# A straight-line CIN kernel with reordered first loads and pair sums as one unsplit float32 matmul

### What does this kernel compute?

```python
def _cin_layer(X0, Xi, W, b):            # H = 128
    Wr = W.reshape(H, F0_, Fi)
    return jnp.einsum('hjk,bjd,bkd->bhd', Wr, X0, Xi) + b[None, :, None]
X0 = embedded_features                   # (1024, 39, 16)
Xi = X0
res = []
for W, b in Ws:                          # three layers
    Xi = _cin_layer(X0, Xi, W, b)
    res.append(Xi.sum(axis=2))
return jnp.concatenate(res, axis=1)      # (1024, 384)
```

### What does the change do?

The hardware loop becomes a straight program over 128 tiles, on every engine; with it go the layer 2 of the empty group, the padded 33rd step and two empty pair sums. The pair sums become one float32 matmul of the unsplit `x2` with an unsplit diagonal; so `round_x2` and `round_xn` leave ScalarE, `low_xn` leaves VectorE, `low_x2` leaves GpSimd, and the eight loads that fill a diagonal come from DRAM. A step's products come from one array `x_all`, loaded by one transfer per step. At the start, `w0` and the biases move to ScalarE's queue, step 1's load goes ahead of seven of the ten `w1` chunks, and `w2` is loaded after step 0's products are summed.

```diff
+            def load_x(g, start, stop, done):
+                sp.dma_start(xa[g % 2][:, start:stop, :], x_all[g, :, start:stop, :]).then_inc(done, 16)
+
+            def load_xn(g):
+                sp.dma_start(xn[g % 2][:, :, :], x_row[g * P:g * P + P, :, :]).then_inc(s_xn[g % 2], 16)
+
+            def place_diag(g):
+                for b in range(TILE_B):
+                    rows = slice(b * EMB, (b + 1) * EMB)
+                    sp.dma_start(diag[g % 2][rows, :, b, :],
+                                 x_row[g * P + b * EMB:g * P + (b + 1) * EMB, :, :]).then_inc(s_diag[g % 2], 16)
+
+            for q in range(3):
+                load_x(0, FIRST_SLOTS[q], FIRST_SLOTS[q + 1], s_first[q])
+            load_xn(0)
             w1_v = w1.rearrange("k (j h) -> k j h", h=HID)
             for q in range(CHUNKS):
                 sp.dma_start(w1_f[:, fields_of(q), :], w1_v[:, fields_of(q), :]).then_inc(s_w1[q], 16)
+                if q == 2:
+                    load_x(1, 0, XSLOTS, s_x[1])
+            sp.wait_ge(s_clear, 2)
+            place_diag(0)
+            for g in range(NSTEPS):
+                if g + 2 < NSTEPS:
                     sp.wait_ge(s_out0, g + 1)
+                    load_x(g + 2, 0, XSLOTS, s_x[g % 2])
+                if g == 0:
+                    sp.dma_start(w2_s[:, :, :].rearrange("p j h -> p (j h)"), w2).then_inc(s_w2, 16)
+                if g + 1 < NSTEPS:
+                    if g > 0:
+
+                        sp.wait_ge(s_dve, TILES * ND * g)
+                        sp.wait_ge(s_act, TILES * NA * g)
+                    load_xn(g + 1)
+                    if g > 0:
+
+                        sp.wait_ge(s_pair, TILES * g)
+                    place_diag(g + 1)
...
-            def pair_sums(tile, u):
-                pe.wait_ge(s_x2l, tile + 3)
-                pe.wait_ge(s_pair_sb, tile + 3)
-                par, t = u // TILES % 2, u % TILES
-                split_matmul(pair_ps[:, :, :], x2_h[u % 2][:, :], x2_l[u % 2][:, :],
-                             diag_h[par][:, t, :, :], diag_l[par][:, t, :, :], True, True).then_inc(s_pair, 1)
-
+            def pair_sums(tile):
+                par, t = tile // TILES % 2, tile % TILES
+                if t == 0:
+                    pe.wait_ge(s_diag[par], DIAG_LOADS * (tile // TILES // 2 + 1))
+                pe.wait_ge(s_x2, tile + 1)
+                if tile > 0:
+                    pe.wait_ge(s_pair_sb, tile)
+                pe.matmul(pair_ps[:, :, :], x2[tile % 2][:, :], diag[par][:, t, :, :],
+                          start=True, stop=True).then_inc(s_pair, 1)
             def layer2(i, js):
                 if js.start == 0:
-                    pe.wait_ge(s_pair_sb, TRIP_TILES * i + 3)
-                    pe.wait_ge(s_out2, i + 1)
-                    pe.wait_ge(s_w2, 16)
+                    pe.wait_ge(s_pair_sb, GROUP_TILES * (i + 1))
+                    if i > 0:
+                        pe.wait_ge(s_out2, i)
+                    else:
+                        pe.wait_ge(s_w2, 16)
...
-            with pe.Fori(0, TRIPS) as i:
-                for a in range(PER_TRIP):
-                    g = PER_TRIP * i + a + 1
...
+            for tile in range(NTILES):
+                g, t = tile // TILES, tile % TILES
+                if t == 0:
+                    pe.wait_ge(s_x1l, g + 1)
+                for c in range(CHUNKS):
+                    r = t * CHUNKS + c
+                    if r in SUM_AT and g + 1 < NSTEPS:
+                        sum_products(g + 1, SUM_AT.index(r))
+                    if c == PAIR_AT and tile >= 2:
+                        pair_sums(tile - 2)
+                    n = tile % GROUP_TILES * CHUNKS + c - R_FROM
+                    if tile >= GROUP_TILES and 0 <= n < R_CHUNKS:
+                        layer2(tile // GROUP_TILES - 1,
+                               slice(n * FIELDS // R_CHUNKS, (n + 1) * FIELDS // R_CHUNKS))
+                    if tile == 0:
+                        pe.wait_ge(s_w1l, c + 1)
+                    layer1(tile, c)
+            pair_sums(NTILES - 2)
+            pair_sums(NTILES - 1)
+            layer2(NGROUPS - 1, slice(0, FIELDS))
...
-            def round_x2(tile, par):
-                act.wait_ge(s_x2, tile + 3)
-                act.activation(x2_h[par][:, :], x2[par][:, :], ACT.Copy).then_inc(s_x2h, 1)
-
-            def round_xn(g, par, loads):
-                act.wait_ge(s_xn[par], loads)
-                act.activation(xn_h[par][:, :, :], xn[par][:, :, :], ACT.Copy).then_inc(s_xnh, 1)
-
-
...
+            for dst, src in ((w0_a, w0a), (w0_b, w0b)):
+                act.dma_start(dst[:, :, :].rearrange("p g m -> p (g m)"), src).then_inc(s_w0_in, 16)
+            act.dma_start(b0_s[:, :], b0.rearrange("(h o) -> h o", o=1)).then_inc(s_consts, 16)
+            act.dma_start(b2_s[:, :], b2.rearrange("(h o) -> h o", o=1)).then_inc(s_consts, 16)
+            act.dma_start(b1_row[:, :], b1.rearrange("(o h) -> o h", o=1).to_broadcast([P, HID])).then_inc(s_consts, 16)
...
-            def low_xn(par):
-                dve.tensor_tensor(xn_l[par][:, :, :], xn[par][:, :, :], xn_h[par][:, :, :].bitcast(F32),
-                                  ALU.subtract).then_inc(s_xnl, 1)
...
-            def low_x2(tile, par):
-                pool.wait_ge(s_x2h, tile + 2)
-                pool.tensor_tensor(x2_l[par][:, :], x2[par][:, :], x2_h[par][:, :].bitcast(F32),
-                                   ALU.subtract).then_inc(s_x2l, 1)
...
-            with pool.Fori(0, TRIPS) as i:
-                for u in range(TRIP_TILES):
-                    tile, par = TRIP_TILES * i + u, u % 2
-                    whole, half = acc_a[par][:, :, :], acc_a[par][:, 0:2, :]
-                    chained = CHAIN * (tile + 1)
...
+            for tile in range(NTILES):
+                par = tile % 2
+                whole, half = acc_a[par][:, :, :], acc_a[par][:, 0:2, :]
+                chained = CHAIN * tile
+                for k in range(NA - 1):
+                    pool.wait_ge(s_act, act_through(tile, ACT_CHUNKS[k + 1]))
+                    add(whole, whole, prod[k][:, :, :], chained + k).then_inc(s_chain, 1)
+                add(half, half, acc_a[par][:, 2:4, :], chained + NA - 1).then_inc(s_chain, 1)
+                pool.wait_ge(s_dve, dve_through(tile, DVE_CHUNKS[-1]))
+                add(half, half, acc_d[par][:, :, :], chained + NA).then_inc(s_chain, 1)
+                if tile >= 2:
+                    pool.wait_ge(s_pair, tile - 1)
+                add(x2[par][:, :], acc_a[par][:, 0, :], acc_a[par][:, 1, :],
+                    chained + CHAIN).then_inc(s_x2, 1)
```

More of the change, by code:

```diff
@@ L15 @@
 NSTEPS = COLS // STEP
[L16 to L19, removed]
+NTILES = NSTEPS * TILES
+GROUP_TILES = 16
+NGROUPS = NTILES // GROUP_TILES
+GROUP_B = GROUP_TILES * TILE_B
 COPIES = P // FIELDS
@@ L26 @@
 FULL = (FIELDS + 1) // 2 // COPIES
-GROUPS = FULL + 1
+ZT = FULL + 1
 FIRST_EXTRA = FULL * COPIES
@@ L58 @@
 BANKS = 4
-FORM_AT = [4 * g for g in range(GROUPS)]
+FORM_AT = [4 * g for g in range(ZT)]
 ROUND_AT = [r + 1 for r in FORM_AT]
@@ L89, in act_through, with cin_kernel @@
 def act_through(tile, c):
-    return NA * (tile + 1) + ACT_CHUNKS.index(c) + 1
+    return NA * tile + ACT_CHUNKS.index(c) + 1
 def dve_through(tile, c):
-    return ND * (tile + 1) + sum(fields_of(k).stop - fields_of(k).start for k in DVE_CHUNKS if k <= c)
-def cin_kernel(nc, x_twice, x_rep, x_last, x_row, w0a, w0b, w1, w2, b0, b1, b2, out):
+    return ND * tile + sum(fields_of(k).stop - fields_of(k).start for k in DVE_CHUNKS if k <= c)
+def cin_kernel(nc, x_all, x_row, w0a, w0b, w1, w2, b0, b1, b2, out):
     with ExitStack() as ctx:
@@ L114, in cin_kernel @@
         pair_ps = psum("pair_ps", [P, TILE_B, JX])
[L115 to L121, removed]
+        r_ps = psum("r_ps", [P, GROUP_B])
+        w0_a = sb("w0_a", [P, ZT, HID])
+        w0_b = sb("w0_b", [P, ZT, HID])
+        w0_h = sb("w0_h", [P, ZT, HID], F32R)
+        w0_l = sb("w0_l", [P, ZT, HID], F32R)
         w1_h = sb("w1_h", [P, FIELDS, HID], F32R)
@@ L129, in cin_kernel @@
         b2_16 = sb("b2_16", [P, 1])
-        xs = [sb(f"xs{p}", [P, FULL, STEP]) for p in range(2)]
-        xr = [sb(f"xr{p}", [P, STEP]) for p in range(2)]
-        xl = [sb(f"xl{p}", [LAST_ROWS, 2, STEP]) for p in range(2)]
+        xa = [sb(f"xa{p}", [P, XSLOTS, STEP]) for p in range(2)]
         xn = [sb(f"xn{p}", [P, TILES, JX]) for p in range(2)]
[L136 to L140, removed]
+        diag = [sb(f"diag{p}", [P, TILES, TILE_B, JX]) for p in range(2)]
         x1_h = [sb(f"x1_h{p}", [P, STEP], F32R) for p in range(2)]
@@ L151, in cin_kernel @@
         x2 = [sb(f"x2_{p}", [P, HID]) for p in range(2)]
-        x2_h = [sb(f"x2_h{p}", [P, HID], F32R) for p in range(2)]
-        x2_l = [sb(f"x2_l{p}", [P, HID], F32R) for p in range(2)]
-        pair = sb("pair", [P, JX, TRIP_B])
+        pair = sb("pair", [P, JX, GROUP_B])
         w1_f = pair[:, 0:FIELDS, :]
```

(197 more changed lines are left out.)

225 lines of the change are left out of this document (46 added, 179 removed).

### What did one profiled run look like?

The page is one execution under the profiler, slowest core; times in us unless marked ns, Lnnn a source line. Parts: engine busy times, 40 slices in busy tenths (PEclk is TensorE's granted clock), DMA queues, the critical chain, the costliest instruction groups (busy, mean ns, idle before and its releaser), DMA issues.

```text
span 1270.8 us, 27995 instructions
## 1 busy us (share of the span) xinstructions
PE 1191.4 (94%) x5559; PEld 982.8 (77%) x5559; DVE 1064.0 (84%) x3018; ACT 936.2 (74%) x3132; POOL 1046.7 (82%) x1047
## 2 busy tenths in 40 slices
PE   2699998999899998999989999899989999899996
PEld 1588887888788886888868888788878888688885
DVE  4579996899879997799967999689977999779992
ACT  3568885788758886688866888578875888668882
POOL 3569996799859997799977999679985999779994
PEclk9799998999999999999989999899999999999998
DMA  9823333333313333033331333333331333303331
GB/s 223 180 45 71 70 76 76 74 71 70 71 36 77 79 79 81 6 78 78 78 79 31 69 70 75 76 70 74 70 67 40 77 79 79 81 7 78 78 78 54
DMA packets 89789, 93.81 MB, mean 74 GB/s; under 512 B 45826, under 2 KB 50306, under 8 KB 89498
## 3 DMA queue, kind: packets, MB, share of 16 engines
q1 hardware_dynamic: 89626, 92.42, 33.7%
HBM read 85.39 MB, written 1.57 MB: 68 GB/s over the span
## 4 chain that ended last, share of the span: by engine, by line
PE 73%; issue 11%; POOL 7%; DVE 3%; ACT 2%; SPq 2%; DMA 2%; POOLq 0%; DVEq 0%; ACTq 0%
PE y L302 18%; PE y L304 18%; PE y L303 18%; PE r_ps L348 6%; POOL acc_a L625 6%; PE x_ps L302 3%; PE x_ps L304 3%; PE x_ps L303 3%; DVE acc_d L544 2%; DMA xl<-x_last 2%; PE pair_ps L302 2%; ACT prod L415 1%; PE pair_ps L303 1%; PE pair_ps L304 1%; SPq L269 1%
## 5 line engine op out<-in xcount | busy, mean ns | idle before, releaser
L625 POOL TENSOR_TENSOR acc_a<-acc_a,prod 128x512 f32<-128x512 f32 x512 | 686.4, 1341 | 155.6 <-ACT prod L415 120.3
L544 DVE SCALAR_TENSOR_TENSOR acc_d<-y,xn,acc_d 128x128 f32<-128x128 f32 x2176 | 615.2, 340 | 59.1 <-PE y L304 33.9
L415 ACT ACTIVATE prod<-y,xn 128x128 f32<-128x128 f32 x2048 | 580.1, 382 | 104.8 <-PE y L304 100.6
L302 PE MATMUL y<-w_h,x_h 128*128 128x512 f32 (+1 forms) x1280 | 512.1, 400 | 44.5 <-DVE acc_d L544 41.1
L304 PE MATMUL y<-w_h,x_l 128*128 128x512 f32 (+1 forms) x1280 | 502.3, 392 | 0.0
L303 PE MATMUL y<-w_l,x_h 128*128 128x512 f32 (+1 forms) x1280 | 501.9, 392 | 0.0
L302 PEld LDWEIGHTS y<-w_h,x_h 128*128 128x128 f32 x1280 | 244.6, 191 | 105.5 <-DVE acc_d L544 48.9
L304 PEld LDWEIGHTS y<-w_h,x_l 128*128 128x128 f32 x1280 | 243.8, 190 | 52.0
L303 PEld LDWEIGHTS y<-w_l,x_h 128*128 128x128 f32 x1280 | 245.1, 191 | 45.3
L394 ACT ACTIVATE z_h<-z 128x512 fp32r<-128x512 f32 (+1 forms) x228 | 136.9, 600 | 144.7 <-DVE z L492 132.1
L492 DVE TENSOR_TENSOR z<-xs,xr 128x512 f32<-128x512 f32 x195 | 192.8, 988 | 60.3 <-issue 36.9
(11 more groups left out here) (51 smaller groups left out, 713.7 us busy)
## 6 DMA issues: line engine op xcount, KB each, us to landing
xs<-x_twice SPq DMA_DIRECT2D x99, 468.0 KB
xl<-x_last SPq DMA_DIRECT2D x34, 408.0 KB
xr<-x_rep SPq DMA_DIRECT2D x34, 256.0 KB
xs<-x_twice SPq DMA_DIRECT2D x33, 132.0 KB
diag_h<-xn_h SPq DMA_DIRECT2D x264, 10.0 KB, 1.8
diag_l<-xn_l SPq DMA_DIRECT2D x264, 10.0 KB, 1.8
xn<-x_row SPq DMA_DIRECT2D x33, 80.0 KB, 12.2
w_s<-w SPq DMA_DIRECT2D x1, 2496.0 KB, 26.0
```

The costliest lines, as they stand in the source:

```text
L302: pe.matmul(out_, w_h, m_h, start=start, stop=False)
L415: last = act.activation(dst[:, s, :], y[bank][:, s, :], ACT.Copy, scale=xn[a % 2][:, t, CJ * c + s:CJ * c + s + 1])
L544: step = dve.scalar_tensor_tensor(out=acc, in0=y[bank][:, s, :], scalar=x, in1=acc if f else b1_row[:, :], op0=ALU.mult, op1=ALU.add)
L625: return pool.tensor_tensor(out_, in0, in1, ALU.add)
```

### What were the times without the change?

| | |
|---|---|
| median of 3 runs | 1270.87 us (1268.06 to 1270.99) |
| profiled execution, its span | 1270.8 us |
| busy: PE, PEld, DVE, ACT, POOL | 1191.4, 982.8, 1064.0, 936.2, 1046.7 us |
| chain that ended last | PE 73%, issue 11%, POOL 7%, DVE 3% |
| moved in the first two of 40 slices (31.8 us each) | 223 and 180 GB/s |

### Faster or slower?

The kernel now needs 5.8% less time.

The changed kernel takes 1196.26 us (median of 4 runs, 1195.77 to 1197.38) against 1269.63 us for the kernel before: a ratio of 0.942, 95% interval 0.940 to 0.944, or 73 us less. It lies 0.3 us inside the lower edge of the predicted range, less than the runs differ among themselves; the predicted case was 1214 us.

What follows compares the result with a forecast made beforehand. The prediction took TensorE to bound the kernel inside a trip. Its terms, -52 - 8.7 - 4.4 - 0.9 + 16 - 6 - 1, summed to -57 us, giving 1214 us, with a range of 1196 to 1236 us.

Steps and rivals of the forecast that it cites:

- The seven inner ends of the loop's trips: At the trip ends, where TensorE idles: a straight program has no jump, seven boundaries at 7.5 us each, -52 us.
- What ScalarE, VectorE and GpSimd lose (the roundings and low parts of x2 and xn) is mostly off the path: Inside a trip: TensorE is busy throughout, the other engines have slack, so relieving them mostly brings nothing; no term in the sum.
- The pair sum's dearer matmul: On TensorE, 128 tiles: float32 pair sum estimated at 0.56 us against 0.44 us for three split passes, +16 us.
- The start: At the start: step 1's load no longer stands behind seven w1 chunks, which then land late themselves; -6 us.
- The empty group and the padded step: On TensorE: 78 records of layer 2 leave, -8.7 us, and 19 passes of 0.23 us, -4.4 us.
- The rival, gaps from refilling the instruction stream: Straight program: refill gap comes 15 times in place of 7, nothing saved, 8 x 7.5 us added, 1326 us; slower: 0.05.

### Why the prediction came out right, and where its reasons failed

The forecast was a gain, by 57 us; it was 73 us. Direction and range held, the range by 0.3 us, which is less than the runs differ: that the time lies inside and not outside is luck. Two of the steps behind it did not hold.

**Main cause of the outcome.** The change lets TensorE set the pace from 26 us to the end: its idle time falls from 79 to 29 us, and its busy time by 26 us. No one part does this. Unrolling the loops alone gained 12 us; unsplitting the pair sums alone, in the loop, lost 35 us; with both, and with the new start, 73 us were gained. Putting the split pair sums back into the changed kernel cost 37 us, putting back the old transfers of the first two steps 18 us.

**The seven inner ends of the loop's trips, priced at 7.5 us each, 52 us in all: the price held, the claim that it would simply be saved did not.** With four jumps fewer the kernel took 28 us less; 16 tiles, from one start of layer 2 to the next, take 151.2 us with a jump among them and 143.7 us without one. But with the loops unrolled entirely and the pair sums still split, 16 tiles take 148.4 us: the chain of waits turns from TensorE to GpSimd (66%), and 41 of the 53 us are lost again. Why the straight program is slower there than the one with half the jumps is open: the latter runs at 143.6 us already in its first 16 tiles, ahead of any jump.

**"What ScalarE, VectorE and GpSimd lose (the roundings and low parts of x2 and xn) is mostly off the path": this step failed.** It was read from a trip of the looped kernel, where TensorE was busy throughout. That reading was right for that kernel and said nothing about the straight one. There the split costs 37 us, on balance with a matmul that saves TensorE 13 us (128 x 0.105 us). It is not either engine's share alone: an extra subtraction per tile on GpSimd in the changed kernel (1196.6 us), and the rounding of x2 on ScalarE with its wait for GpSimd (1197.8 us), each left the time as it was within 1.6 us. With the rounding alone that wait came to 1.4 us in total; with the whole split it came to 82.6 us, TensorE then waited 18.1 us for ScalarE's `prod`, as it never does in the changed kernel, and TensorE's idle time was 57 us in place of 29 us. So the account is that GpSimd, with its subtraction, delivers x2 too late for ScalarE, and ScalarE then holds up TensorE. This is argued from the waits; the two halves together were not tried. The sum was not hurt, since the change takes the split out; the prediction hadn't counted on that, and it is luck.

**The pair sum's dearer matmul, 16 us more: nearly right on TensorE, wrong as a term of a sum.** (128 times the forecast 0.12 us is 15 us, not 16.) Two records of 0.27 us against three of 0.145 us make 13 us over 128 tiles. What the unsplit pair sum does to the whole time depends on the surroundings: 35 us more with the loops, 37 us less in the straight program.

**The start, 6 us less by the order of the loads: mis-sized, and for the wrong reason.** It gained 18 us. In the changed kernel, moving step 1's load and w0 back to their old places in the queue changed nothing (1195.5 us); cutting the rows of the first loads to 2 KB changed nothing (1196.4 us); the old transfers of the first two steps, in several pieces, most of them of part of the partitions, cost 18 us (1214.3 us) and brought the first 20 us from 331 down to 202 GB/s. I had taken 200 GB/s as given in both kernels. This term is 12 of the 16 us by which the forecast was short.

**The empty group and the padded step, 14 us less.** Not tried by themselves. What the traces allow: layer 2 of the first real group starts 35.5 us earlier than before (178.16 against 213.64 us); the start (18 or 19 us) and one jump (7.5 us), less 1.7 us for 16 dearer pair sums, explain about 24, and 11 us are left where 8.7 us were forecast for the empty group.

**The rival, gaps from refilling the instruction stream, at 1326 us:** out. VectorE's gaps at the trip ends (36.9 us in seven gaps ahead of its products in the kernel before) do not appear once the loops are unrolled, and "issue" is 1% of the changed kernel's chain. What a jump's 7.5 us consist of, no run shows.

**Why the sum was nearly right all the same.** It priced every part at TensorE's pace, and the changed kernel as a whole does run at that pace. Priced so with the measured sizes, and with the empty group and the padded step as forecast, it reads: seven jumps -53, start -18, empty group and padded step -14, pair sums +13, that is -72 us. For the unrolled loops alone or the unsplit pair sums alone the same sum would have failed by tens of microseconds: -53 against the measured -12 us, +13 against +35 us.

### What carries over to other kernels?

When several engines are near their limit (here TensorE 94%, VectorE 84%, GpSimd 82%), a term read from one engine's rows holds only as long as that engine keeps the pace: ask what the pace becomes when the stall goes, and look for an engine that waits, in its own order, for a result of another one that runs late: here ScalarE's wait for GpSimd's x2 grew from 18.1 to 85.6 us when the loops alone were unrolled. Price a loop's end by the distance between two recurring instructions with and without it, not by the idle time alone. Before the order of loads is argued about, read the rate that each kind of transfer reaches.

### What did the runs show of the hardware that was not expected?

A product of two operands in SBUF on VectorE takes 0.70 us or more than twice that, depending on what GpSimd does. From the changed kernel's timeline of VectorE, and of GpSimd at that time:

```profile
13.82 0.70 DVE L423 TENSOR_TENSOR z<-xa 128x512 f32<-128x512 f32 x1
...
17.07 1.68 DVE L423 TENSOR_TENSOR z<-xa 128x512 f32<-128x512 f32 x1
```

```profile
16.91 4.65 POOL L547 TENSOR_TENSOR w_l<-pair,w_h 128x512 fp32r<-128x512 f32 x3 [13.91 <-ACT w_h L375]
```

GpSimd was idle until 16.91 us, and the first product took 0.70 us; the one that overlapped its work took 1.68 us. The subtraction for z_l, with one operand in PSUM, takes 0.68 to 0.69 us in either stretch. The Trainium skill, SBUF — State Buffer, section "Who interferes with whom", says that a VectorE instruction with two SBUF inputs contends with a GpSimd instruction that reads SBUF, and that the order of issue decides which of them blocks; the trace agrees with the contention, and which of the two blocks the other, no run here shows. The mean of this product from 215 to 340 us was 867, 996, 1132 and 1268 ns in kernels with the same products (the changed one, the one before, the changed one with GpSimd's extra subtraction, the one before with unsplit pair sums). The longest mean belongs to a kernel whose GpSimd has less to do than before, so the amount of GpSimd's work doesn't order them; that it is how the two engines' work falls in time is argued.

The old transfers of the first two steps, most of them of 39, 11 or 102 partitions, kept the DMA engines busy, too: in the first 20 us their share was 0.83 at 202 GB/s, against 0.89 at 331 GB/s for the new ones over 128 partitions. The Trainium skill, DMA: Bandwidth & Descriptors, section "Why a DMA increments its semaphore by 16 and not by 1", says that a transfer runs on the largest number of engines up to 16 that divides the slowest dimension of both its sides; as an estimate from that page, 13, 11 and 6 engines for 39, 11 and 102 partitions. The trace does not bear this out as the whole reason: the engines' mean share fell by a fifteenth and the rate by two fifths, so the busy time itself moved fewer bytes.
